# Four small edits around two attentions: low halves on another engine, an order of copies, fillers, and the order of queries

## Chip, cores and metric

One Trainium2 chip, all 8 cores. Each core holds an eighth of the tokens as "its own" and computes everything else it needs itself; the cores don't talk to each other. The time is the device time of the slowest core, in microseconds. The engines are TensorE (PE; PEld is its weight load), VectorE (DVE), ScalarE (ACT), GpSimd (POOL) and SyncE (SP, here only DMA).

## The reference

`x` is 1024 tokens by 128, the context 6404 rows by 128. Four residual blocks follow one another:

```
x = x + tanh(g_xattn[0]) * slot_attention(layernorm(x), ctx)   # 3 iterations, GRU update
x = x + tanh(g_ffn[0])   * experts0(layernorm(x))              # 64 experts, top 8, one shared
x = x + tanh(g_xattn[1]) * cross_attention(layernorm(x), ctx)  # 16 heads of 64
x = x + tanh(g_ffn[1])   * experts1(layernorm(x))              # 8 experts, soft weights
```

In an iteration of the slot attention the softmax runs over the 1024 slots for each context row, and then each slot averages the context rows by these weights:

```
scores = (q_proj @ k_proj.T) * SCALE
attn = softmax(scores, axis=-2)                       # over the slots
attn = attn / (sum(attn, axis=-1) + EPS)              # over the context rows
slots = gru_cell(attn @ v_proj, slots, ...)
```

So all 1024 slots are needed in the first two iterations; in the third a core needs only the sums of its own 128 slots.

## The kernel before

**Slot attention** (`slot_attention`, L568 to L1042). Three passes (`it` 0, 1, 2) over the 51 tiles of 128 context rows (`UT` = 51). Products are made of 16-bit halves: a "high" half and what is left, the "low" half. For tile `j`:

- PE: `scores(j)`, six matmuls of 512 columns (L678 to L680).
- DVE: `shift(j)`, the maximum over the 1024 slots (L941) and its negative (L944).
- ACT: `exps(j)` (L825), the exponentials with their sum.
- DVE: the reciprocal of the sum (L952). ACT: `rows_high(j)`, the row times the reciprocal, rounded to 16 bits (L831, tile `slot_vh`). Then the low half `slot_vl`.
- POOL: the low half of the exponentials (L917; in the third pass L903 for even `j`, and DVE's L955 for odd ones).
- PE: `values(j)`, three products into the accumulators: L701 (high by high), L705 (needs `slot_vl`), L712 (needs the low exponentials).

In passes 0 and 1 (`own` false) all eight slot tiles are accumulated (24 matmuls), and `slot_vl` is one instruction of DVE (L962). In pass 2 (`own` true) one slot tile is accumulated (3 matmuls), and `slot_vl` is two instructions of POOL for every `j`: L907 into a single buffer `v32`, then L910. The engines' orders are the order of the Python loops; each engine runs its own list in order and waits for semaphores.

Beside this the kernel turns the layer-normed context rows for the later cross attention: PE turns a tile into PSUM (`turn_ln`, L721 and L722), and in passes 0 and 1 DVE copies it out (`turned_ln`, L969) every second step, 23 times in each pass, behind the L962 of its step. In pass 2 ACT does the copying, five times.

At the end of pass 2 PE has no more scores to compute, and runs matmuls on zeros (`keep_awake`, L61, 512 columns each) between its real work: three after `values(j)` for the last tiles, five after the last. The products of a gate that need only the old slots (`early_gates`, L733) stand ahead of `values(49)` and `values(50)`. After the loop: denominators and averages on DVE (L996 to L1002), the turn of the averages (L780), the gate products (L733), the sigmoids on ACT, then ten fillers (`AWAKE_GATES`, L794) while POOL, ACT and DVE finish the GRU. The new slots come from DVE's L1022; PE turns them (L796), and DVE adds them to `x` (L1041).

**OwnNorm** (L1045 to L1082) is the layer norm of the core's own 128 rows ahead of each of the other three blocks: nine fillers on PE (`AWAKE`), while DVE and ACT make the normed rows (L1067 last); then PE turns them (L1074) and ACT copies them (L1082).

**Cross attention** (`cross_attention`, L1367 on). The 16 heads run in five groups of 1, 3, 4, 4 and 4. Ahead of the main loop each head's query is one product (L1459, two instructions of PE in the trace for one fp32 matmul, of 128 columns each). For the first head PE also makes the products of its query with all keys, 13 "uses" of a side bank (L1473), and DVE takes the maximum of each (L1605). There are three side banks: use `i` waits until DVE has read use `i - 3`. After the 13 maxima come DVE's `spread` (L1623, L1624), PE's `shift` (L1482), DVE's L1608, ACT's L1551, DVE's L1630, and then the main loop's first scores. ACT copies each group of queries out of PSUM twice (L1546) once the whole group is there (`qk_ps`), and PE's main loop starts only after all five (`q0_done`).

Of the kernel before, what the change touches and what calls it, by code (L numbers as in the profile page):

```python
# [44 lines left out]
def top(ap):  # L45

    return ap.bitcast(BF16).rearrange("p (n b) -> p b n", b=2)[:, 1, :]
# [520 lines left out]
def slot_attention(k, scope, sq):  # L568
# [10 lines left out]
    def cut(j):  # L579
# [8 lines left out]

    s_ready, nb_ready, exp_done, el_ready, rec_ready, vh_ready, vl_ready, pv_done, m_dve, v32_ready = (
        k.sem(f"sm_{n}") for n in ("s", "nb", "exp", "el", "rec", "vh", "vl", "pv", "dve", "v32"))  # L590
    den_ready, zn_pool, zn_act, nz_ready, acc_done, gh_ps = (k.sem(f"sg_{n}") for n in ("den", "zn_pool", "zn_act", "nz", "acc", "gh_ps"))
# [5 lines left out]
    ACC = 4  # L597
    acc = [ps[:, ACC + i // 3, (D + 1) * (i % 3):(D + 1) * (i % 3) + D + 1] for i in range(TT)]
    AWAKE, AWAKE_GATES, AWAKE_LAST = 9, 10, 5

    GR, GZ, GN, GH = 0, 2, 4, 6
# [45 lines left out]
    with nc.Block() as block:  # L647
        @block.tensor
        def _(pe):
            for it in range(NITER):  # L650
# [45 lines left out]
                def values(j):  # L696
# [5 lines left out]
                    for i in tiles(it):  # L702
                        if i == 0:
                            pe.wait_ge(vl_ready, n0 + j + 1)
                        pe.matmul(acc[i], top(e[:, q, tile(i)]), vl[:, q, :], start=False, stop=False, skip_group_check=True)  # L705
# [87 lines left out]
                pe.wait_ge(z_ready, gates_before(it) + 1)  # L793
                keep_awake(k, pe, GZ, AWAKE_GATES)  # L794
            pe.wait_ge(slots_ready, 2 * NITER + 1)
# [84 lines left out]
        def _(pool):  # L880
            for it in range(NITER):
# [13 lines left out]
                for j in range(UT):  # L895
                    q = j % R
                    if own:
# [3 lines left out]
                        if j % 2 == 0:  # L901
                            pool.wait_ge(exp_done, n0 + j + 1)
                            pool.tensor_tensor(el[:, q, 0:TO], e[:, q, 0:TO], top(e[:, q, 0:TO]), ALU.subtract).then_inc(el_pool, 1)  # L903
                        if j:
                            pool.wait_ge(vl_ready, n0 + j)
# [23 lines left out]
        def _(dve):  # L929
            m_chain, g_chain = Chain(dve, m_dve), Chain(dve, g_dve)  # L930
            for it in range(NITER):
# [14 lines left out]
                def scaled(j):  # L946
# [10 lines left out]
                    if cut(j):  # L957
                        at = slice(0, cut(j))
                        dve.tensor_tensor(el[:, q, at], e[:, q, at], top(e[:, q, at]), ALU.subtract)
                    dve.wait_ge(rec_ready, n0 + j + 1)  # L960
                    dve.wait_ge(vh_ready, n0 + j + 1)
# [3 lines left out]
                def turned_ln(n):  # L965
                    if n is None:
# [3 lines left out]
                                      1.0, None, ALU.mult).then_inc(nt_done, 1)  # L970

                ahead = 2 if own else 1
                for j in range(ahead):
                    shift(j)
                for j in range(UT):
                    if own:
                        scaled(j)
                    if j + ahead < UT:
                        shift(j + ahead)
                    if not own:  # L980
                        scaled(j)
                        turned_ln(ln_tile(it, j - 4))

# [61 lines left out]
class OwnNorm:  # L1045
# [22 lines left out]

    AWAKE = 9

# [296 lines left out]
def cross_attention(k, scope):  # L1367
# [84 lines left out]
    with nc.Block() as block:  # L1452
        @block.tensor
        def _(pe):
            norm.tensor(pe, NORM_BANK)
            pe.wait_ge(norm.ready, norm.use)
            def queries(n):
                for i, h in enumerate(HEAD_GROUPS[n]):
                    ins = pe.matmul(ps[:, Q_BANK + n, tile(i)], k.wqk_h[:, h, :], k.xo_t[:, :], start=True, stop=True)  # L1459
                ins.then_inc(qk_ps, 1)  # L1460

            queries(0)

# [52 lines left out]
            for i, use in enumerate(first_uses):  # L1516
                side(use)
                if i >= NSIDE - 1 and i - NSIDE + 2 < NG:
                    queries(i - NSIDE + 2)
                elif i >= NSIDE:  # L1520

                    pe.wait_ge(q0_done, 1)
                    keep_awake(k, pe, Q_BANK, AWAKE if use == first_uses[-2] or use == first_uses[-1] else 1)

# [180 lines left out]
```

## Time and profile before

| what | us |
|---|---|
| median of 3 runs (lowest to highest) | 847.11 (845.66 to 848.94) |
| the profiled execution, its own time | 848.4 |
| its span, slowest core (core 3) | 846.7 |
| spans of the eight cores | 840.4 to 846.7 |
| pass 0, from its first scores to the start of its last values | 48.4 to 192.2 |
| pass 2, last values to the turn of the new slots | 454.8 to 460.0 |
| first experts' layer, its first product to its last | 463.5 to 481.9 |
| queries and first maxima | 485.8 to 496.2 |

Times in the rows are microseconds from the start of the span of core 3. A row of the timeline is one instruction, or several of the same line merged (`x8`); its second number is from the start of the first to the end of the last. `[0.54 <-ACT slot_vh L831]` means that the engine was idle for 0.54 us before it and which instruction released it. Matmuls are pipelined, so one that shows 0.38 us lets the next start much earlier: the pace is read from the starts.

### The profile page before, as it was taken

The numbers are of one execution on the slowest core, as the hardware profiler recorded it, in microseconds if no ns is written. First come the engines' busy times: TensorE is split into PE (matmuls) and PEld (weight loads), VectorE is DVE, ScalarE is ACT, GpSimd is POOL, SyncE is SP. The second block draws the span as 40 slices with busy tenths as digits, with TensorE's granted clock in tenths as the row PEclk, the third lists the DMA queues.
The fourth block names the chain that finished last, engine by engine and source line by source line (L and its number), as shares of the span: only waits on it lengthen the run. The fifth ranks groups of instructions, "written<-read, shape, count | busy, mean of one in ns | idle before, by whom it ended". The sixth has DMA issues, their size and how long they took to land. (4 is left out here: it accounts for less than half of the span.)

```text
span 846.7 us, 16680 instructions; the slowest of 8 cores (840.4 to 846.7 us)
## 1 busy us (share of the span) xinstructions
PE 809.7 (96%) x6147; PEld 491.8 (58%) x6147; DVE 551.5 (65%) x1247; ACT 473.8 (56%) x959; POOL 493.4 (58%) x584
## 2 busy tenths in 40 slices
PE   3689999999999999999998999999999999999998
PEld 1557777774677777645444667555444444444458
DVE  5867777785777777679995387873765376421133
ACT  4865666666556666579997545335333433444441
POOL 3448888871788888338884036445445544555520
PEclk9999999999999999999999999999999999999999
DMA  8900000000000000000001600000000000000000
GB/s 211 293 17 2 2 2 2 2 1 1 2 2 1 2 2 2 2 0 2 1 2 59 241 2 2 0 1 1 1 1 1 1 0 2 1 1 1 0 1 4
DMA packets 11265, 18.37 MB, mean 22 GB/s; under 512 B 944, under 2 KB 10672, under 8 KB 10800
## 3 DMA queue, kind: packets, MB, share of 16 engines
q1 hardware_dynamic: 11184, 17.32, 6.8%
q8 instruction: 48, 0.79, 0.4%
q14 instruction: 33, 0.27, 0.1%
HBM read 17.25 MB, written 0.07 MB: 20 GB/s over the span
## 5 line engine op out<-in xcount | busy, mean ns | idle before, releaser
L1583 POOL TENSOR_TENSOR x_exps_lo<-x_exps 128x512 f16<-128x512 f32 (+2 forms) x204 | 171.0, 841 | 181.0 <-ACT x_exps L1567 141.4
L1567 ACT ACTIVATE x_exps<-ps 128x512 f32<-128x512 f32 (+2 forms) x255 | 130.2, 512 | 181.0 <-PE ps L1500 180.5
L917 POOL TENSOR_TENSOR slot_exps_lo<-slot_exps 128x1024 f16<-128x1024 f32 (+1 forms) x102 | 189.0, 1853 | 61.7 <-ACT slot_exps L825 61.6
L941 DVE TENSOR_REDUCE slot_mx<-ps 128x1 f32<-128x1024 f32 x153 | 185.8, 1214 | 7.2 <-PE ps L680 5.9
L825 ACT ACTIVATE slot_exps<-ps,slot_nb 128x1024 f32<-128x1024 f32 x153 | 168.6, 1102 | 11.2 <-DVE slot_nb L944 9.9
L1605 DVE TENSOR_REDUCE run_max<-ps 128x1 f32<-128x512 f32 (+1 forms) x208 | 130.5, 666 | 51.8 <-PE ps L1473 49.6
L831 ACT ACTIVATE slot_vh<-ctx_rows,slot_rec 128x129 f16<-128x129 f32 x153 | 61.6, 403 | 106.3 <-DVE slot_rec L952 106.3
L678 PE MATMUL ps<-slot_qh,ctx_rms_t_hi 128*128 128x512 f16 x302 | 115.5, 383 | 3.3 <-ACT slot_exps L825 3.1
L679 PE MATMUL ps<-slot_ql,ctx_rms_t_hi 128*128 128x512 f16 x302 | 115.4, 382 | 0.0
L680 PE MATMUL ps<-slot_qh,ctx_rms_t_lo 128*128 128x512 f16 x302 | 115.3, 382 | 0.0
L962 DVE SCALAR_TENSOR_TENSOR slot_vl<-ctx_rows,slot_rec,slot_vh 128x129 f16<-128x129 f32 x102 | 59.2, 580 | 54.2 <-ACT slot_vh L831 54.2
L1596 DVE TENSOR_TENSOR x_exps_lo<-x_exps 128x512 f16<-128x512 f32 (+1 forms) x51 | 33.3, 652 | 83.9 <-PE ps L1512 73.0
L1509 PE MATMUL ps<-x_exps,ctx_ln_rows 128*128 128x512 bf16 (+2 forms) x255 | 87.5, 343 | 0.0
L1510 PE MATMUL ps<-x_exps,ctx_ln_rows 128*128 128x512 bf16 (+2 forms) x255 | 87.1, 341 | 0.0
L1500 PE MATMUL ps<-q_shifted_hi,ctx_ln_t 128*128 128x512 f16 (+2 forms) x255 | 85.7, 336 | 0.0
L1512 PE MATMUL ps<-x_exps_lo,ctx_ln_rows 128*128 128x512 f16 (+2 forms) x255 | 85.3, 334 | 0.2 <-POOL x_exps_lo L1583 0.2
L1499 PE MATMUL ps<-q_shifted_lo,ctx_ln_t 128*128 128x512 f16 (+2 forms) x255 | 85.5, 336 | 0.0
L1498 PE MATMUL ps<-q_shifted_hi,ctx_ln_t 128*128 128x512 f16 (+2 forms) x255 | 85.3, 335 | 0.1
L705 PE MATMUL ps<-slot_vl,slot_exps 128*128 128x129 f16 x851 | 73.8, 222 | 1.4 <-POOL slot_vl L910 1.0
L701 PE MATMUL ps<-slot_vh,slot_exps 128*128 128x129 f16 x851 | 73.6, 222 | 0.1
L712 PE MATMUL ps<-slot_vh,slot_exps_lo 128*128 128x129 f16 x851 | 73.6, 221 | 0.0
L1473 PE MATMUL ps<-ctx_ln_t,q_hi 128*128 128x512 f16 (+1 forms) x208 | 69.3, 372 | 1.0 <-ACT q_hi L1546 0.5
(250 smaller groups left out, 1199.1 us busy)
## 6 DMA issues: line engine op xcount, KB each, us to landing
ffn_w<-in_ffn_w SPq DMA_DIRECT2D x1, 6144.0 KB, 22.2
ffn_w<-in_ffn_w SPq DMA_DIRECT2D x1, 4224.0 KB, 21.4
ctx_rows<-in_ctx SPq DMA_DIRECT2D x1, 1024.0 KB, 11.5
ctx_rows<-in_ctx SPq DMA_DIRECT2D x1, 896.0 KB, 10.1
ctx_rows<-in_ctx SPq DMA_DIRECT2D x1, 768.0 KB, 6.7
slot_w<-in_slot_w SPq DMA_DIRECT2D x1, 576.0 KB, 9.7
x_rows<-in_x SPq DMA_DIRECT2D x1, 512.0 KB, 6.5
ctx_rows<-in_ctx SPq DMA_DIRECT2D x1, 512.0 KB, 8.8
```

What stands on the lines that cost most here:

```text
L678: pe.matmul(o, k.pth[:, tile(j)], qh[:, half(h)], start=True, stop=False)
L679: pe.matmul(o, k.pth[:, tile(j)], ql[:, half(h)], start=False, stop=False)
L680: ins = pe.matmul(o, k.ptl[:, tile(j)], qh[:, half(h)], start=False, stop=True)
L825: act.activation(e[:, j % R, :].rearrange("p (h n) -> p h n", h=2), ps[:, b:b + 2, :], ACT.Exp, bias=nb[:, j % R, :], accum_out=sums[:, j ...
L917: pool.tensor_tensor(el[:, q, at], e[:, q, at], top(e[:, q, at]), ALU.subtract).then_inc(el_ready, 1)
L941: m_chain(dve.tensor_reduce(mx[:, q, :], ps[:, b:b + 2, :], AX.XY, ALU.max))
L1500: pe.matmul(o, k.n_t[:, j, 1, :], qh[:, b, w], start=False, stop=True).then_inc(s_ready, 1)
L1509: pe.matmul(o, k.n_rows[:, j, 0, :], eh, start=j == 0, stop=False)
L1510: pe.matmul(o, k.n_rows[:, j, 1, :], eh, start=False, stop=False)
L1567: act.activation(e[:, u % R, 0:w], ps[:, u % NSB, 0:w], ACT.Exp).then_inc(exp_done, 1)
L1583: pool.tensor_tensor(el[:, q, 0:w], e[:, q, 0:w], top(e[:, q, 0:w]), ALU.subtract).then_inc(pool_low, 1)
L1605: dve.tensor_reduce(runmax[:, h, g:g + 1], ps[:, bank(use), 0:keys], AX.X, ALU.max).then_inc(side_free, 1)
```

## The change

1. In passes 0 and 1, DVE's copy of the turned tile (`turned_ln`) moves from behind the low rows (L962) to between the reciprocal (L952) and the low rows. In the last two tiles of a pass, where DVE also makes a part of the low exponentials, it stands behind that part.
2. In pass 2, the low rows of the last three tiles (`j` = 48, 49, 50) are made by DVE in one instruction, `own_rows_low`, and no longer by POOL in two. They count in a semaphore of their own, `vl_last`. DVE makes those of tile `j - 1` after its work of step `j`.
3. Six fillers instead of ten at the end of pass 2 (`AWAKE_OWN`), and eight instead of nine in each of the three norms.
4. The queries are made two heads at a time, behind the uses 2 to 8 of the side banks (one behind use 9), and no longer a group of three or four behind each of the uses 2 to 5. The single fillers behind the uses 6 to 9 go.

```diff
+    AWAKE_OWN = 6
     AWAKE, AWAKE_GATES, AWAKE_LAST = 9, 10, 5
+
+    OWN_CUT = UT - 3
...
                         if i == 0:
-                            pe.wait_ge(vl_ready, n0 + j + 1)
+                            late = max(0, j - OWN_CUT + 1) if own else 0
+                            pe.wait_ge(vl_ready, n0 + j + 1 - late)
+                            if late:
+                                pe.wait_ge(vl_last, late)
...
-                keep_awake(k, pe, GZ, AWAKE_GATES)
+                keep_awake(k, pe, GZ, AWAKE_OWN if own else AWAKE_GATES)
...
+                        if j >= OWN_CUT:
+                            continue
                         if j:
                             pool.wait_ge(vl_ready, n0 + j)
...
                         dve.tensor_tensor(el[:, q, at], e[:, q, at], top(e[:, q, at]), ALU.subtract)
+                    turned_ln(ln_tile(it, j - 4))
                     dve.wait_ge(rec_ready, n0 + j + 1)
                     dve.wait_ge(vh_ready, n0 + j + 1)
...
+                def own_rows_low(j):
+                    q = j % R
+                    dve.wait_ge(rec_ready, n0 + j + 1)
+                    dve.wait_ge(vh_ready, n0 + j + 1)
+                    dve.scalar_tensor_tensor(out=vl[:, q, :], in0=k.rows[:, j, :], scalar=rec[:, q, :],
+                                             in1=vh[:, q, :], op0=ALU.mult, op1=ALU.subtract).then_inc(vl_last, 1)
...
                     if not own:
                         scaled(j)
-                        turned_ln(ln_tile(it, j - 4))
+                    elif j > OWN_CUT:
+                        own_rows_low(j - 1)
+                if own:
+                    own_rows_low(UT - 1)
...
-    AWAKE = 9
+    AWAKE = 8
...
-            queries(0)
+            def query(h):
+                n = [h in hs for hs in HEAD_GROUPS].index(True)
+                ins = pe.matmul(ps[:, Q_BANK + n, tile(h - HEAD_GROUPS[n][0])], k.wqk_h[:, h, :], k.xo_t[:, :], start=True, stop=True)
+                if h == HEAD_GROUPS[n][-1]:
+                    ins.then_inc(qk_ps, 1)
+
+            query(0)
...
                 side(use)
-                if i >= NSIDE - 1 and i - NSIDE + 2 < NG:
-                    queries(i - NSIDE + 2)
+                h = 2 * (i - NSIDE) + 3
+                if NSIDE - 1 <= i and h < HEADS:
+                    query(h)
+                    if h + 1 < HEADS:
+                        query(h + 1)
```

## Rows read from the trace of the kernel before

**Rows 1.** The page of the profile: busy time, share and instructions of each engine.

```profile
PE 809.7 (96%) x6147; PEld 491.8 (58%) x6147; DVE 551.5 (65%) x1247; ACT 473.8 (56%) x959; POOL 493.4 (58%) x584
```

**Rows 2.** Busy time by stretches of core 3, in the first pass: us busy and instructions of each engine, granted clock, DMA.

```profile
96.00:108.00 12.00, 12.00 (x145) 9.12 (x144) 9.34 (x20) 7.38 (x16) 9.61 (x10) 1.00 0.01 2
```

**Rows 3.** Timeline of all engines, one step of the first pass: start us, us, engine, line, operation, tiles, count, idle before.

```profile
102.51 1.89 POOL L917 TENSOR_TENSOR slot_exps_lo<-slot_exps 128x1024 f16<-128x1024 f32 x1 [0.84 <-ACT slot_exps L825]
...
103.26 0.41 ACT L831 ACTIVATE slot_vh<-ctx_rows,slot_rec 128x129 f16<-128x129 f32 x1 [0.83 <-DVE slot_rec L952]
...
103.77 0.78 DVE L962 SCALAR_TENSOR_TENSOR slot_vl<-ctx_rows,slot_rec,slot_vh 128x129 f16<-128x129 f32 x1 [0.54 <-ACT slot_vh L831]
...
104.48 0.41 DVE L969 TENSOR_SCALAR ctx_ln_t<-ps 128x256 f16<-128x256 f32 x1
...
104.70 0.62 PE L705 MATMUL ps<-slot_vl,slot_exps 128*128 128x129 f16 x8
```

**Rows 4.** All instructions of L962: duration min/median/max in ns, first and last start.

```profile
L962 DVE SCALAR_TENSOR_TENSOR slot_vl<-ctx_rows,slot_rec,slot_vh x102: 344/484/1383, 53.3 to 352.3; 128x129 f16<-128x129 f32 x102
```

**Rows 5.** Timeline of the end of the third pass (own rows only).

```profile
452.32 0.74 ACT L831 ACTIVATE slot_vh<-ctx_rows,slot_rec 128x129 f16<-128x129 f32 x2
...
452.86 0.41 POOL L910 TENSOR_TENSOR slot_vl<-slot_v,slot_vh 128x129 f16<-128x129 f32 x1 [0.19 <-ACT slot_vh L831]
...
453.23 0.39 POOL L903 TENSOR_TENSOR slot_exps_lo<-slot_exps 128x128 f16<-128x128 f32 x1
...
453.32 0.23 PE L705 MATMUL ps<-slot_vl,slot_exps 128*128 128x129 f16 x1 [0.16 <-POOL slot_vl L910]
...
453.45 0.81 PE L61 MATMUL ps<-zero_h 128*128 128x512 f16 x3
...
454.10 0.39 PE L733 MATMUL ps<-slots_t,slot_w 128*128 128x128 f32 x2
...
454.77 0.23 PE L705 MATMUL ps<-slot_vl,slot_exps 128*128 128x129 f16 x1 [0.23 <-POOL slot_vl L910]
...
454.84 0.22 PE L712 MATMUL ps<-slot_vh,slot_exps_lo 128*128 128x129 f16 x1
```

**Rows 6.** Timeline of the gates of the third pass and the turn of the own rows.

```profile
455.89 0.14 PEld L780 LDWEIGHTS ps<-ident,slot_exps 128*128 128x128 f32 x1 [0.25 <-DVE slot_exps L1002]
455.98 0.27 PE L780 MATMUL ps<-ident,slot_exps 128*128 128x128 f32 x1
...
457.82 2.33 PE L61 MATMUL ps<-zero_h 128*128 128x512 f16 x10 [0.27 <-ACT slot_exps L873]
...
458.99 0.29 DVE L1022 TENSOR_TENSOR slots_t<-ps,slot_exps 128x128 f32<-128x128 f32 x1
...
459.99 0.27 PE L796 MATMUL ps<-ident,slots_t 128*128 128x128 f32 x1
```

**Rows 7.** Timeline of the norm ahead of the second attention.

```profile
483.19 2.10 PE L61 MATMUL ps<-zero_h 128*128 128x512 f16 x9 [1.08 <-PEq L1182]
...
484.52 0.34 DVE L1067 TENSOR_SCALAR n_rows<-x_rows,n_sc 128x128 f32<-128x128 f32 x1
...
485.12 0.27 PE L1074 MATMUL ps<-ident,n_rows 128*128 128x128 f32 x1
```

**Rows 8.** Timeline of the queries and the first thirteen maxima.

```profile
487.14 3.11 DVE L1605 TENSOR_REDUCE run_max<-ps 128x1 f32<-128x512 f32 x5 [2.28 <-PE ps L1473]
...
488.26 1.05 PE L1459 MATMUL ps<-x_own_t,wqk_heads 128*128 128x128 f32 x8
...
490.25 0.38 PE L1473 MATMUL ps<-ctx_ln_t,q_hi 128*128 128x512 f16 x1
...
490.67 0.69 DVE L1605 TENSOR_REDUCE run_max<-ps 128x1 f32<-128x512 f32 x1 [0.41 <-PE ps L1473]
...
491.78 4.01 DVE L1605 TENSOR_REDUCE run_max<-ps 128x1 f32<-128x512 f32 x7 [0.41 <-PE ps L1473]
...
492.21 0.72 ACT L1546 ACTIVATE ffn_w<-ps,q_gain_scale 128x512 f32<-128x512 f32 x1
```

More of the change, by code:

```diff
@@ L587, in slot_attention @@
     n32 = k.sb("ctx_ln_f32", [P, D], FP32, scope)
-    s_ready, nb_ready, exp_done, el_ready, rec_ready, vh_ready, vl_ready, pv_done, m_dve, v32_ready = (
-        k.sem(f"sm_{n}") for n in ("s", "nb", "exp", "el", "rec", "vh", "vl", "pv", "dve", "v32"))
+    s_ready, nb_ready, exp_done, el_ready, rec_ready, vh_ready, vl_ready, vl_last, pv_done, m_dve, v32_ready = (
+        k.sem(f"sm_{n}") for n in ("s", "nb", "exp", "el", "rec", "vh", "vl", "vl_last", "pv", "dve", "v32"))
     den_ready, zn_pool, zn_act, nz_ready, acc_done, gh_ps = (k.sem(f"sg_{n}") for n in ("den", "zn_pool", "zn_act", "nz", "acc", "gh_ps"))
@@ L1456, in _ @@
             pe.wait_ge(norm.ready, norm.use)
[L1457 to L1460, printed above, removed]
-            queries(0)
+            def query(h):
[4 more added lines that the diff above has]
+            query(0)
             def side(use):
```

## The prediction

> **What bounds the kernel now.** I read the page first. TensorE is busy for 96% of the span, the next engine for 65% [rows 1]. So the end is set by TensorE's list: an edit pays only where TensorE stands still, or runs fillers, for something that the edit brings earlier. Then the busy time by stretches: in the middle of pass 0 TensorE is busy for 12.00 of 12.00 us at a granted clock of 1.00, that is 2.4 GHz, while VectorE has 9.34 [rows 2]. Then the timeline at the four places that the edits touch, always with one question: which instruction did TensorE's next real product wait for, and what ends right after it.
>
> **Edit 1, copies ahead of the low rows: 0.** In a step of pass 0 VectorE idles 0.54 us for ScalarE's high rows, makes the low rows (0.78), and then copies (0.41, of which the next instruction overlaps a part) [rows 3]. The edit puts the copy into that idle time: it would start with 0.54 us to go and needs 0.41, so the low rows start when they did and the next maximum some 0.3 to 0.4 earlier. There are 46 such steps, so VectorE gains up to 46 x 0.41 = 19 us of room. What is that worth? TensorE takes the low rows at 104.70, and they are ready at 103.77 + 0.78 = 104.55 [rows 3]; it doesn't wait now, there or anywhere in that stretch [rows 2]. Room on an engine ahead of a full one is worth nothing: 0. Can it cost? The copy could wait for TensorE's turn, but that stands two loop steps back, ahead of the maximum just taken; so no. Bounds: 0 below, and above a gain of 19 us if all copies were on the path, against which the full TensorE row speaks.
>
> The 0.78 has a reason that matters for edit 2. GpSimd's low exponentials run from 102.51 to 104.40, and the low rows that began at 103.77 end 0.15 after that [rows 3]; the same instruction takes 344 ns at its shortest, 484 in the middle and 1383 at its longest [rows 4]. It is held while GpSimd runs. The Trainium skill (SBUF — State Buffer, section "SBUF: two separate sides") says that a VectorE instruction with two SBUF inputs and a GpSimd instruction that reads SBUF exclude each other over a shared port pair, the one that starts first keeping it to its end. The trace agrees: 103.77 to 104.55 against 104.40.
>
> **Edit 2, the last three low rows on VectorE: -0.51.** Before, the chain at the end of pass 2 is GpSimd's. ScalarE's two last high rows are made from 452.32 to 453.06, the first ready at about 452.72 (0.41 each, the second overlapping); GpSimd ends the low rows of tile 49 at 452.86 + 0.41 = 453.27, makes low exponentials until 453.62, then two instructions for tile 50, and TensorE's L705 of tile 50 starts at 454.77 [rows 5]. After: VectorE has nothing left but the reciprocals. Tile 49: high rows 452.72, about 0.10 until VectorE starts (103.67 to 103.77 [rows 3]), 0.344 for the instruction [rows 4], so 453.16, and L705 follows 0.05 later at 453.21 instead of 453.32. From there TensorE's own list runs: 0.13 to the three fillers, 0.65 for them, 0.22 for the early gate, then L701, L705 and L712 of tile 50 with 0.06 between them [rows 5]. That is 453.21 + 0.13 + 0.65 + 0.22 + 0.12 = 454.33 for L712, which now starts at 454.84 [rows 5]: 0.51 gained. The low rows of tile 50 are ready at 453.50 and no longer wait for anything. What is late next is TensorE itself, by its fillers. Everything behind (denominators, averages, turn, gates) starts from L712 and moves along. GpSimd's only work there, the low exponentials of tile 50 (0.39 [rows 5]), moves forward to right behind the exponentials; if it holds VectorE for its whole length, the gain falls to 0.12 to 0.17. Bounds: a gain of 0.6, and a loss of 0.5, were the instruction held for its longest 1.383; there is no GpSimd instruction of such length in this place, so I take 0.51.
>
> By the rule of the Trainium skill's SBUF page the hold is decided by who starts first: low exponentials at about 452.45 would be through at 452.85 and delay VectorE's 452.82 by a few hundredths; the sum would be the same to 0.05.
>
> **Edit 3, fillers: -0.57 and -0.34.** Ten fillers from 457.82 take (2.33 - 0.81) / (10 - 3) = 0.217 each (the 0.81 of three [rows 5]), so the last lets TensorE go at 459.99, exactly where L796 starts; the slots that it turns are ready at 458.99 + 0.29 = 459.28 [rows 6]. With six, TensorE is free at 459.12. The slots are then what it waits for: 0.05 to the weight load and 0.09 from there to the matmul (455.89 and 455.98 [rows 6]), so 459.42, 0.57 earlier. Bounds 0.45 to 0.6. In the norm, nine fillers from 483.19 end at 485.14 and L1074 starts at 485.12; its rows are ready at 484.52 + 0.34 = 484.86 [rows 7]. With eight, TensorE is free at 484.92 and the product starts at 484.86 + 0.14 = 485.00: 0.12. There are three norms; at the last the rows are later by 0.02, so 0.34 in all. Bounds 0 (should the load need the filler's slot) to 0.36. What the fillers cover is the clock. After the change TensorE idles 0.3 us before L796; it idles 1.08 us ahead of the norm's fillers today, and what follows runs at the fast pace (nine in 2.10) [rows 7]. I cost that at nothing.
>
> **Edit 4, queries two by two: -1.01.** Here the path is VectorE's thirteen maxima. Five in a row take 3.11, one 0.69, so the pace is (3.11 - 0.69) / 4 = 0.605. They start at 487.14, stand for 0.41 ahead of 490.67 and again ahead of 491.78, because TensorE puts four queries (eight instructions, 1.05 with the tail) between two uses [rows 8]. Without a stand the thirteenth starts at 487.14 + 12 x 0.605 = 494.40; now it starts at 491.78 + 6 x 0.605 = 495.41: 1.01. Does TensorE feed that? A query is two instructions of 0.11 each ((1.05 - 0.27) / 7), so a use with two queries takes 0.22 + 0.44 = 0.66, a little more than 0.605. Use 3 can start once use 0 is read, 487.14 + 0.69 + 0.05 = 487.88; a use reaches VectorE 0.42 after its start (490.25 to 490.67 [rows 8]), so 488.30 against 488.96 when VectorE wants it. The lead of 0.66 shrinks by 0.055 per use and is still 0.33 at use 9, after which no queries follow. What is late next? The last group of queries is done at about 492.3 instead of 491.4, and ScalarE copies it in 0.7 + 0.7, so 493.9 instead of 492.9 (492.21 + 0.72 [rows 8]); nobody wants it before the shift at about 495.3. Bounds: 0.6 (TensorE's pace rules from use 3 on) to 1.01.
>
> **Sum.** 0 + 0.51 + 0.57 + 0.34 + 1.01 = 2.43 us. The profiled execution took 848.4 (span 846.7), 1.3 above the median of the runs; it would take 846.0, and the median 847.11 becomes 844.7. That is 0.29%, under the 0.5% that a measurement of this kernel can tell from no change.
>
> **Rivals.**
>
> (a) Only the queries and the ten fillers pay: GpSimd's low exponentials hold the low rows (0.15 instead of 0.51), and the norms give nothing. 0.15 + 0.57 + 0.8 = 1.5, so 845.6. For it: the median of 484 against the 344 that I used [rows 4]. Against: both of GpSimd's neighbours there are gone.
>
> (b) The room on VectorE is worth something after all: low rows are ready only 0.15 us before TensorE takes them [rows 3], so on a core where they come 0.25 later TensorE would wait 0.10 in each of the 46 steps, which the edit gives back. 46 x 0.10 = 4.6, with the rest 7.0: 840.1. Against: TensorE is full through the stretch [rows 2].
>
> (c) Slower: TensorE's clock falls to 1.2 GHz. The place is the end of pass 2, where four fillers go and 0.3 us of idleness comes before L796, with more just after it; the first experts' layer would then start at half speed. One us of full-speed work takes two at that level, so it costs one: from 2.43 us of such work on the kernel is slower than before. The layer is 18.4 us long (463.5 to 481.9) and TensorE is on its path throughout, so all of it would cost 18, and a third 6.1: 850.8. Against: the gap of 1.08 us without a fall [rows 7].
>
> (d) Nothing arrives at the end, because at each place something else ends at the same time: 847.1. The weakest place for this is edit 4, where ScalarE's copies end 1.4 before they are wanted, so it isn't likely.
>
> **How the numbers follow.** The forecast (a gain of 1.9 to 2.8) 0.64; (a) 0.18; (b) 0.06; (c) 0.04; (d) 0.08. The runs before lie 3.3 us apart, so a median of a few carries about 1 us. Eight in ten: from 842.4 (the forecast's 2.8, and a low median) to 847.4 ((d), and (a) with a high one). Faster by over 0.5% means under 842.9: all of (b) and a small share of the forecast by that scatter, 0.12. Slower by over 0.5% means above 851.3: part of (c), 0.03. Within: 0.85.
>
> **What would show it.** at the end of pass 2, L701, L705 and L712 of tile 50 on one another without a gap; L796 about 0.14 us after the end of L1022; L1074 about 0.14 after L1067; thirteen maxima of VectorE in one unbroken row, and 1.0 us less from the first to L1623; passes 0 and 1 of the same length to 0.3 us, with VectorE's idle time moved from ScalarE's high rows to TensorE's scores. The prediction is wrong if the passes 0 and 1 get shorter, if low rows on VectorE take over 0.5 us at the end of pass 2, or if the granted clock is lower behind 459 than before.

## The result, and the profile after

The median is 845.13 us, against 847.4 for the kernel before in the same comparison (17 executions of each). The ratio is 0.9973, with a 95% interval of 0.9964 to 0.9981: a gain of 2.3 us, between 1.6 and 3.1. In some executions of either kernel a die shows a lower granted clock over long stretches, 0.81, and takes 2% and more longer; the ratio leaves these out, and every stretch given from here on is read on cores that don't show it (before, cores 4 to 7; after, all eight). The forecast was 844.7 and a gain of 2.4. The profiled execution took 846.1 us, its span 844.4.

A third of a per cent can't be located in whole times. So the span is cut at the starts of instructions that both kernels have:

| stretch | before | after | forecast of the gain |
|---|---|---|---|
| passes 0 and 1 (first zero product of pass 0 to the last of the eight L692 products of pass 1) | 305.4 | 305.3 | 0 |
| pass 2, from there to its last product | 99.3 | 98.8 | 0.51 |
| gates and GRU, until `x` is updated | 5.46 | 4.86 | 0.57 |
| norm and first experts' layer | 22.23 | 22.13 | 0.12 |
| norm ahead of the cross attention, to the first query | 3.23 | 3.13 | 0.12 |
| first query to the largest maximum | 10.06 | 9.01 | 1.01 |
| the rest of the cross attention | 321.8 | 321.8 | 0 |
| norm ahead of the last experts' layer | 3.23 | 3.13 | 0.10 |
| last experts' layer | 22.2 | 22.2 | 0 |
| all of it | 793.0 | 790.5 | 2.43 |

L692 is the high-by-high product of the last values of a pass, L689 before; the expectations below call this place "the first last-value product". The same cut on all eight cores of the kernel after gives 790.4 to 790.6. What lies ahead of pass 0 varies far more than that: it began at 44.7 to 51.7 us on the eight cores of the profiled execution after. That is why core 2 is the slowest there: it was the latest to begin (51.7), not the slowest to work. All cuts of the experiments leave this start out.

The page of the kernel after; its second line answers to [rows 1], the last to [rows 4]. Columns of the groups: number, total us and mean ns | idle time before them and what ended it.

```profile
span 844.4 us, 16635 instructions; the slowest of 8 cores (837.5 to 844.4 us)
PE 804.8 (95%) x6116; PEld 490.8 (58%) x6136; DVE 559.6 (66%) x1250; ACT 473.5 (56%) x959; POOL 493.6 (58%) x578
...
L971 DVE SCALAR_TENSOR_TENSOR slot_vl<-ctx_rows,slot_rec,slot_vh 128x129 f16<-128x129 f32 x102 | 64.5, 632 | 39.3 <-ACT slot_vh L837 39.3
```

TensorE is still the engine that is busy throughout; L971, the low rows of passes 0 and 1, is the old L962. The timeline of core 2 after, by place: one step of pass 0 [rows 3], the end of pass 2 [rows 5], the turn of the slots [rows 6], the norm [rows 7], the queries [rows 8].

```profile
106.31 0.41 DVE L978 TENSOR_SCALAR ctx_ln_t<-ps 128x256 f16<-128x256 f32 x1
...
106.42 0.40 ACT L837 ACTIVATE slot_vh<-ctx_rows,slot_rec 128x129 f16<-128x129 f32 x1 [1.38 <-DVE slot_rec L960]
...
106.93 0.36 DVE L971 SCALAR_TENSOR_TENSOR slot_vl<-ctx_rows,slot_rec,slot_vh 128x129 f16<-128x129 f32 x1 [0.22 <-ACT slot_vh L837]
...
107.46 1.22 DVE L949 TENSOR_REDUCE slot_mx<-ps 128x1 f32<-128x1024 f32 x1 [0.17 <-PE ps L683]
...
107.71 0.62 PE L711 MATMUL ps<-slot_vl,slot_exps 128*128 128x129 f16 x8
...
453.69 0.74 ACT L837 ACTIVATE slot_vh<-ctx_rows,slot_rec 128x129 f16<-128x129 f32 x2
...
453.95 0.40 POOL L909 TENSOR_TENSOR slot_exps_lo<-slot_exps 128x128 f16<-128x128 f32 x1 [1.94 <-ACT slot_exps L831]
...
454.18 0.70 DVE L985 SCALAR_TENSOR_TENSOR slot_vl<-ctx_rows,slot_rec,slot_vh 128x129 f16<-128x129 f32 x2 [0.20 <-ACT slot_vh L837]
...
454.68 0.22 PE L711 MATMUL ps<-slot_vl,slot_exps 128*128 128x129 f16 x1 [0.19 <-DVE slot_vl L985]
...
454.79 0.81 PE L61 MATMUL ps<-zero_h 128*128 128x512 f16 x3
...
455.44 0.38 PE L739 MATMUL ps<-slots_t,slot_w 128*128 128x128 f32 x2
...
455.72 0.22 PE L711 MATMUL ps<-slot_vl,slot_exps 128*128 128x129 f16 x1
455.77 0.22 PE L718 MATMUL ps<-slot_vh,slot_exps_lo 128*128 128x129 f16 x1
...
458.75 1.47 PE L61 MATMUL ps<-zero_h 128*128 128x512 f16 x6 [0.27 <-ACT slot_exps L879]
...
459.92 0.29 DVE L1041 TENSOR_TENSOR slots_t<-ps,slot_exps 128x128 f32<-128x128 f32 x1
...
460.27 0.33 PE L802 MATMUL ps<-ident,slots_t 128*128 128x128 f32 x1
460.64 0.35 DVE L1060 SCALAR_TENSOR_TENSOR x_rows<-ps,tanh_gates,x_rows 128x128 f32<-128x128 f32 x1 [0.42 <-PE ps L802]
...
483.42 1.89 PE L61 MATMUL ps<-zero_h 128*128 128x512 f16 x8 [1.08 <-PEq L1201]
...
484.75 0.35 DVE L1086 TENSOR_SCALAR n_rows<-x_rows,n_sc 128x128 f32<-128x128 f32 x1
485.15 0.14 PEld L1093 LDWEIGHTS ps<-ident,n_rows 128*128 128x128 f32 x1 [0.34 <-DVE n_rows L1086]
485.15 0.33 PE L1093 MATMUL ps<-ident,n_rows 128*128 128x128 f32 x1
485.57 0.28 ACT L1101 ACTIVATE x_own_t<-ps 128x128 f32<-128x128 f32 x1
...
487.27 7.60 DVE L1628 TENSOR_REDUCE run_max<-ps 128x1 f32<-128x512 f32 x13 [2.18 <-PE ps L1493]
```

Four things to see. The copy L978 now lies beside ScalarE's high rows. In the tail nothing waits any more for GpSimd's low rows of tile 50, and L711 and L718 of tile 50 (455.72, 455.77) follow on TensorE's own list. The slots are turned at 460.27, 0.06 after they are made (459.92 + 0.29 = 460.21); before, they lay 0.71 us (459.28 to 459.99 [rows 6]). And thirteen maxima form one unbroken row of 7.60 us.

### The profile page after: what moved, and what is told of

Same layout as the page of the kernel before. It is cut to its first block and busy times, and to the rows that moved or that the text cites. A ratio compares the mean times of both kernels' runs of the same rounds, so it can differ in the third digit from the quotient of the medians.

```text
span 844.4 us, 16635 instructions; the slowest of 8 cores (837.5 to 844.4 us)
## 1 busy us (share of the span) xinstructions
PE 804.8 (95%) x6116; PEld 490.8 (58%) x6136; DVE 559.6 (66%) x1250; ACT 473.5 (56%) x959; POOL 493.6 (58%) x578
## 5 line engine op out<-in xcount | busy, mean ns | idle before, releaser
L949 DVE TENSOR_REDUCE slot_mx<-ps 128x1 f32<-128x1024 f32 x153 | 185.9, 1215 | 13.6 <-PE ps L683 10.2
L971 DVE SCALAR_TENSOR_TENSOR slot_vl<-ctx_rows,slot_rec,slot_vh 128x129 f16<-128x129 f32 x102 | 64.5, 632 | 39.3 <-ACT slot_vh L837 39.3
L1530 PE MATMUL ps<-x_exps,ctx_ln_rows 128*128 128x512 bf16 (+2 forms) x254 | 86.7, 341 | 1.2
L1529 PE MATMUL ps<-x_exps,ctx_ln_rows 128*128 128x512 bf16 (+2 forms) x236 | 80.1, 339 | 0.0
L711 PE MATMUL ps<-slot_vl,slot_exps 128*128 128x129 f16 x851 | 73.6, 221 | 1.1 <-DVE slot_vl L985 0.5
L704 PE MATMUL ps<-slot_vh,slot_exps 128*128 128x129 f16 x851 | 73.1, 221 | 0.1
L718 PE MATMUL ps<-slot_vh,slot_exps_lo 128*128 128x129 f16 x851 | 73.1, 221 | 0.0
```

Of the source, the lines that this page charges most:

```text
L949: m_chain(dve.tensor_reduce(mx[:, q, :], ps[:, b:b + 2, :], AX.XY, ALU.max))
L1530: pe.matmul(o, k.n_rows[:, j, 1, :], eh, start=False, stop=False)
```

## The experiments

Twelve kernels ran. They are compared by the stretches of the table above and not by whole times.

### The four edits, each alone

Each kernel is the kernel before with one of the four edits of the change and nothing else, so the diffs are the four parts of the one shown above.

First the copies (edit 1).

> The kernel before with edit 1 alone (the copies ahead of the low rows). Theory (TensorE's list is the bound of passes 0 and 1, the copies only shift VectorE's idle time): from the first zero product of pass 0 to the first last-value product of pass 1 it takes 305.4 us on a core whose clock stays at 2.4 GHz, as before (305.4) and as in the changed kernel (305.3); no stage changes by over 0.1. Rival (VectorE's room is worth something): that stretch is shorter by 0.5 to 4.6.

Then the last three low rows on VectorE (edit 2).

> The kernel before with edit 2 alone (three low rows on VectorE in pass 2). Theory (the last low rows were GpSimd's chain): from ScalarE's last two high rows to the last product of the pass 2.08 instead of 2.52 us, so the stretch from the last values of pass 1 to there is 98.8 to 98.9 instead of 99.3; nothing else moves. Rival (part of the 0.45 comes from the other edits): less than 0.3.

Then the fillers (edit 3).

> The kernel before with edit 3 alone (six fillers instead of ten, eight instead of nine). Theory: from the last product of pass 2 to the adding of the slots 4.9 instead of 5.5 us, the three norms 0.1 shorter each, the last layer unchanged; granted clock 1.00 behind it. Rival (clock): the first experts' layer takes over 22.2 us between the two additions to x.

Then the queries (edit 4).

> The kernel before with edit 4 alone (queries two by two). Theory: thirteen maxima in one unbroken row of 7.6 us, from the first query to the largest of the maxima 9.0 instead of 10.0 us, the main loop behind it unchanged at 321.8. Rival (ScalarE's copies of the queries, later by 1.0, take the gain back): 9.0 to the maxima, but the first scores of the main loop come less than 0.5 earlier.

Measured, with a dash where a stretch was as before:

| | passes 0, 1 | pass 2 | until `x` updated | norms and layer | first query to maximum | all |
|---|---|---|---|---|---|---|
| before | 305.3 to 305.4 | 99.3 to 99.4 | 5.46 | 22.23, 3.23, 3.23 | 10.06 | 792.9 to 793.1 |
| copies alone | 305.3 to 305.6 | - | - | - | - | 792.8 to 793.2 |
| low rows alone | - | 98.8 to 98.9 | - | - | - | 792.3 to 792.8 |
| fillers alone | - | - | 4.86 | 22.13, 3.13, 3.13 | - | 791.9 to 792.3 |
| queries alone | - | - | - | - | 9.01 | 791.7 to 791.9 |

Each edit moves its own stretch and no other, and the gains add: about 0, 0.5, 0.9 to 1.0 and 1.1 make 2.5, which is what all four together give. So no edit needs another, and none takes from another. Rival (d), (b), and (a) for its low rows, fall here.

### Why the low rows gave 0.44 and not 0.51: two waits

From the start of the two last high rows to the start of the last product it took 2.52 us before (452.32 to 454.84 [rows 5]) and 2.08 after (453.69 to 455.77). TensorE takes L711 of tile 49 at 454.68, 0.15 after VectorE ended it (454.18 + 0.35 = 454.53); the forecast had 0.05. In that place TensorE has two semaphores to wait for, `vl_ready` (long met) and `vl_last`. This kernel waits only for the second:

```diff
-                            pe.wait_ge(vl_ready, n0 + j + 1 - late)
                             if late:
                                 pe.wait_ge(vl_last, late)
+                            else:
+                                pe.wait_ge(vl_ready, n0 + j + 1)
```

> The changed kernel, where TensorE waits for one semaphore ahead of the low products of the last three tiles, not for two (the second had long been met). In the changed kernel L711 starts 0.14 to 0.15 us after VectorE's low rows end, and L705 of before 0.05 after GpSimd's. Theory (the second wait costs the 0.1): L711 of tile 49 starts 0.05 after the low rows end, and the last product of pass 2 comes 0.1 earlier than in the changed kernel (1.98 instead of 2.08 from ScalarE's high rows). Rival (VectorE's write is seen later than GpSimd's): still 0.14 and 2.08.

Its timeline, core 4 (from L704 on the line numbers are one higher than in the kernel after):

```profile
450.06 0.73 ACT L838 ACTIVATE slot_vh<-ctx_rows,slot_rec 128x129 f16<-128x129 f32 x2
...
450.55 0.70 DVE L986 SCALAR_TENSOR_TENSOR slot_vl<-ctx_rows,slot_rec,slot_vh 128x129 f16<-128x129 f32 x2 [0.20 <-ACT slot_vh L838]
...
450.96 0.23 PE L712 MATMUL ps<-slot_vl,slot_exps 128*128 128x129 f16 x1 [0.17 <-DVE slot_vl L986]
...
452.07 0.22 PE L719 MATMUL ps<-slot_vh,slot_exps_lo 128*128 128x129 f16 x1
```

L712 starts at 450.96, 0.06 after VectorE's 450.55 + 0.35 = 450.90. So the 0.05 of the forecast was right for one wait, and a second wait, though met for long, costs 0.09. All eight cores of each kernel say the same to 0.002 us: 0.147 with two waits, 0.057 with one (and 0.056 before, behind GpSimd). The tail is 452.07 - 450.06 = 2.01, 0.07 shorter than after. On the whole stretch this is at the edge of what can be read (98.8 in both).

### Which of the three tiles matters

The one-wait kernel with only tile 50 on VectorE:

```diff
-    OWN_CUT = UT - 3
+    OWN_CUT = UT - 1
```

> The changed kernel with VectorE making the low rows of tile 50 alone (and one wait as in the run before). Theory (the low rows of tile 49 come from either engine at the same time, only those of tile 50 were late): 2.1 us from the high rows to the last product, as with three tiles. Rival (GpSimd's freedom counts for tile 49 and the low exponentials of tile 50): 2.3 to 2.5, near the kernel before.

Its timeline, core 3:

```profile
447.01 0.74 ACT L838 ACTIVATE slot_vh<-ctx_rows,slot_rec 128x129 f16<-128x129 f32 x2
...
447.85 0.36 DVE L986 SCALAR_TENSOR_TENSOR slot_vl<-ctx_rows,slot_rec,slot_vh 128x129 f16<-128x129 f32 x1 [0.54 <-ACT slot_vh L838]
447.92 0.54 POOL L910 TENSOR_TENSOR slot_exps_lo<-slot_exps 128x128 f16<-128x128 f32 x1
...
448.01 0.23 PE L712 MATMUL ps<-slot_vl,slot_exps 128*128 128x129 f16 x1 [0.16 <-POOL slot_vl L919]
...
449.12 0.22 PE L719 MATMUL ps<-slot_vh,slot_exps_lo 128*128 128x129 f16 x1
```

The tail is 449.12 - 447.01 = 2.11, against 2.01 with three tiles and one wait. L712 of tile 49 comes 1.00 after the high rows (448.01 - 447.01), made by GpSimd; before it was 1.00 (453.32 - 452.32 [rows 5]), and after, by VectorE and two waits, 0.99 (454.68 - 453.69). So in the change as it stands tile 49 gave 0.01, because the second wait ate what VectorE won there, and tile 50 gave nearly all: with tile 50 alone the tail is 2.11, with all three and two waits 2.08. Moving the other two tiles was worth 0.10 with one wait and 0.03 with two.

Here too the hold of [rows 3] can be seen from its other side: GpSimd's low exponentials, 0.40 elsewhere in pass 2, took 0.54 when they began at 447.92, inside VectorE's 447.85 to 448.21. On cores 0, 1, 2 and 6 it is 0.54 as well.

### Is VectorE's room in passes 0 and 1 real

Edit 1 moved no time. Two theories give that: the room is real but VectorE isn't the bound, or the copy only moved an idle time about. Doubling the copies tells them apart: each `turned_ln` gets a second copy, into a spare tile, in the kernel before and in the kernel after.

```diff
+                    if n:
+                        dve.wait_ge(spare_done, n)
+                    dve.tensor_scalar(spare[:, :, :], ps[:, ln_bank(it), 0:2 * P].rearrange("p (a n) -> p a n", a=2),
+                                      1.0, None, ALU.mult).then_inc(spare_done, 1)
                     dve.tensor_scalar(k.n_t[:, n, :, :], ...
```

> The kernel before, with each turned tile of passes 0 and 1 copied a second time by VectorE into a spare tile (46 more instructions of 0.41). Theory: VectorE's loop with the copy behind the low rows takes 5.39 us for two steps, TensorE's 5.43, so the next 0.33 us doesn't fit: 0.2 to 0.3 more in each of 46 pairs of steps, 9 to 14 us on the stretch of 305.4. Rival (VectorE has room anyway): 305.4.

> The changed kernel with the same second copy, ahead of the low rows like the first. Theory: the first copy now lies in VectorE's idle time, so the second takes the room that this made: 305.4 plus at most 3 us. Rival (the place of the copy makes no room): as much slower as the kernel before with a second copy, 9 to 14 us.

| | passes 0 and 1 | all |
|---|---|---|
| before | 305.4 | 793.0 |
| before, copies doubled | 316.8 to 317.1 | 804.1 to 804.5 |
| after | 305.3 | 790.5 |
| after, copies doubled | 306.0 to 306.1 | 790.9 to 791.1 |

Before, 46 more copies cost 11.6 us, 0.25 each; after, 0.7. The views of busy time by stretches, core 0 of each, first of the doubled kernel before (length, us of PE, weight load, DVE, ACT and POOL with the number of instructions, then granted clock, DMA share and rate):

```profile
60.00:180.00 120.00, 119.73 (x1307) 84.65 (x1305) 95.59 (x210) 70.85 (x147) 98.08 (x85) 1.00 0.01 2
```

```profile
60.00:180.00 120.00, 119.92 (x1365) 88.35 (x1364) 103.85 (x220) 74.13 (x155) 104.81 (x89) 1.00 0.01 2
```

The second is the doubled kernel after. Against its 1365 matmuls in 120.00 us the doubled kernel before issues 1307, 4% fewer, although it shows as busy 119.73 us of them. That is a trap for whoever reads a bound from the busy share alone. (The stretch has to be long: in stretches of 12 us the kernel before itself shows anything from 131 to 147, by where a step begins.) The waits show it too (total us, number, longest us):

```profile
PEld ps L702 <- ACT slot_vh L832: 9.6, 45, 0.6
```

Nearly every pair of steps, 45 times, TensorE's weight load stands for the high rows, 0.21 us on average and 0.6 at most; they are late since VectorE's reciprocal is. So edit 1 makes about 11 us of room in VectorE, and it is worth nothing to this kernel, as TensorE sets the pace.

### What the fillers hold up

Rival (c) was a fall of the clock. The change takes away seven fillers, four at the end of pass 2 and one in each norm; these kernels take away all that it left in these places, together and by place.

```diff
-    AWAKE_OWN = 6
+    AWAKE_OWN = 0
...
-    AWAKE = 8
+    AWAKE = 0
```

> The changed kernel without any filler at the end of pass 2 and in the three norms. TensorE then does nothing from about 458.7 to 463.8 but one turn of a tile. Theory of rival (c) of the prediction (fillers hold the clock, and their loss is paid in the layer behind): granted clock down to 1.2 GHz behind the norms, the first experts' layer 3 us or more longer than 22.1 between the two additions to x, and the last layer too. Other theory (fillers do nothing at this length of gap): all stages as in the changed kernel, 22.1 and 22.2, since neither the slots nor the normed rows wait for a filler any longer.

The first edit alone:

> The changed kernel without the six fillers at the end of pass 2; the norms keep their eight. The run without any filler lost 2 to 3 us in the first experts' layer and 1.0 to 1.4 us between the first query and the maxima, where products ran at half pace. Theory (the norm's fillers are enough to hold the clock, as 2.1 us of them stand right ahead of the layer): no loss, 22.1 and 9.0, all stages as in the changed kernel. Rival (the gap at the end of pass 2 is what lets the clock fall): 1 to 3 us lost in the first experts' layer, none later.

The second edit alone:

> The changed kernel with the six fillers at the end of pass 2, but none in the three norms. Theory (the norms' fillers hold the clock): the loss of the run without any filler, 2 to 3 us in the first experts' layer, about 1.0 to 1.4 between the first query and the maxima and 1.5 or more in the last layer. Rival (both are needed together): 22.1 in the first experts' layer, losses only behind the other two norms.

| fillers, end of pass 2 / norms | norm and first layer | first query to maximum | last layer | all |
|---|---|---|---|---|
| 10 / 9 (before) | 22.23 | 10.06 | 22.2 | 793.0 |
| 6 / 8 (after) | 22.13 | 9.01 | 22.2 | 790.5 |
| 0 / 8 | 22.1 to 25.1 | 9.01 | 22.2 | 790.6 to 793.6 |
| 6 / 0 | 23.8 to 25.3 | 10.1 to 10.35 | 23.7 to 23.8 | 794.7 to 796.6 |
| 0 / 0 | 24.1 to 25.3 | 10.0 to 10.3 | 23.7 to 23.8 | 794.9 to 796.9 |

With six and eight fillers the first layer took 22.13 on each of the 34 cores of the six kernels that have these numbers. Without the norms' eight it is longer on every core, and so are the queries and the last layer.

Busy time by stretches of the kernel with none, core 2 (columns as above, the granted clock behind the five engines):

```profile
458.00:460.00 2.00, 0.00 (x0) 0.00 (x0) 1.16 (x6) 0.94 (x3) 0.10 (x1) 1.00 1.16 295
460.00:464.00 4.00, 3.35 (x6) 1.74 (x7) 1.79 (x9) 1.58 (x4) 0.00 (x0) 0.55 0.71 246
464.00:468.00 4.00, 4.00 (x8) 1.63 (x7) 1.39 (x2) 0.81 (x2) 0.00 (x0) 0.60 1.12 381
```

TensorE has no matmul in 458 to 460, and the granted clock is 0.55 and 0.60 in the next eight microseconds, the lower of its two levels, 1.2 GHz, for most of them. The first products of the layer, eight of 512 columns each (L1126, the same in both kernels), take 6.47 us against 3.65 on core 2 of the kernel after (the second line):

```profile
461.55 6.47 PE L1126 MATMUL ps<-ffn_w,x_own_t 128*128 128x512 f32 x8
...
464.05 3.65 PE L1126 MATMUL ps<-ffn_w,x_own_t 128*128 128x512 f32 x8
```

The Trainium skill (TensorE: Matmul & The Clock Gate, section "What's actually happening") says that a block of the hardware watches how busy TensorE has been and halves its clock when it was not. The trace agrees, with 0.55 behind the empty stretch.

With the norms' eight fillers but none at the end of pass 2, the cores part. A stretch of that kernel on core 3, in which the norm's fillers end and the layer begins:

```profile
462.00:466.00 4.00, 3.63 (x9) 1.70 (x8) 1.53 (x8) 0.87 (x3) 0.00 (x0) 0.50 1.19 393
```

and the same place on core 4 of the same execution, which is 4 us ahead (its `x` is updated at 455.58, that of core 3 at 459.57):

```profile
458.00:462.00 4.00, 3.58 (x11) 1.77 (x11) 2.56 (x10) 2.08 (x5) 0.00 (x0) 1.00 0.82 356
```

Both run the same program. One fell to 0.50, the other stayed at 1.00. Of cores 2 to 7 four fell, at a cost of 1.3 to 3.0 us in the layer. The cheap one is core 2, where the slow stretch lay earlier and took most of its toll from the norm's fillers themselves, eight in 2.97 us instead of 1.89, and was over before the layer began; its eight L1126 took 3.67 as they should:

```profile
455.25 2.97 PE L61 MATMUL ps<-zero_h 128*128 128x512 f16 x8 [0.70 <-PEq L650]
...
459.29 3.67 PE L1126 MATMUL ps<-ffn_w,x_own_t 128*128 128x512 f32 x8
```

I had expected the norm's fillers to be enough by themselves; that theory fell, and its rival held. The time is that of the slowest core, so a fall on any one of eight may be paid: some fillers at the end of pass 2 are needed, and six were enough. Whether fewer are wasn't tried.

### A version with one wait and no fillers ahead of tile 50

In the tail TensorE's own list is now what is late, with three fillers ahead of the last tile. This kernel is the one-wait kernel without them:

```diff
-                        ... 1 if j + LEAD < UT else 3 if j < UT else AWAKE_LAST)
+                        ... 1 if j + LEAD < UT else 3 if j < UT - 1 else 0 if j < UT else AWAKE_LAST)
```

> The changed kernel with one wait for the last low rows and without the three fillers ahead of the last tile of pass 2 (they now are what is late there, 0.65). Theory: the low rows of tile 50 are ready 0.35 after those of tile 49, so the last product comes 0.1 + 0.6 = 0.6 to 0.7 earlier: 98.1 to 98.3 from the last values of pass 1, and 3.0 us under the kernel before, ratio 0.9964. Rival: the waits inside the tail take it back, 98.8 and a ratio of 0.9973.

```profile
450.03 0.74 ACT L838 ACTIVATE slot_vh<-ctx_rows,slot_rec 128x129 f16<-128x129 f32 x2
...
450.93 0.23 PE L712 MATMUL ps<-slot_vl,slot_exps 128*128 128x129 f16 x1 [0.17 <-DVE slot_vl L986]
...
451.06 0.44 PE L740 MATMUL ps<-slots_t,slot_w 128*128 128x128 f32 x2
...
451.39 0.22 PE L712 MATMUL ps<-slot_vl,slot_exps 128*128 128x129 f16 x1
451.44 0.22 PE L719 MATMUL ps<-slot_vh,slot_exps_lo 128*128 128x129 f16 x1
```

That is its timeline, core 4. The tail is 451.44 - 450.03 = 1.41 instead of 2.08, pass 2 takes 98.2 to 98.3 instead of 98.8, and all of it 789.8 to 789.95 instead of 790.5. The gain of about 0.65 stays to the end, and the first layer takes 22.13 as after, so the clock doesn't fall on cores 2 to 5. Its fastest execution took 843.92 us, with a mean granted clock of 0.994 to 0.998 on all eight cores; the fastest of the kernel before on that chip took 846.10. One execution gives no interval, so it isn't shown on whole times that this version is faster than the change; on the stages it is by about 0.65 us.

## Why the prediction was right, and where it was off

**Edit 1: forecast 0, measured 0.** Passes 0 and 1 take 305.3 instead of 305.4. As it said, VectorE's idle time moved. Waits of VectorE (total us, number, longest us), the first two lines before and the others after:

```profile
DVE slot_vl L962 <- ACT slot_vh L831: 54.2, 98, 0.9
...
DVE slot_mx L941 <- PE ps L680: 5.9, 10, 3.1
```

```profile
DVE slot_vl L971 <- ACT slot_vh L837: 39.3, 98, 0.9
...
DVE slot_mx L949 <- PE ps L683: 10.2, 32, 4.6
```

Before, VectorE waited 54.2 us for the high rows in those 98 waits and 5.9 in 10 for the scores. So 14.9 us of the one wait are gone. In their place all the idle time ahead of the maximum grew from 7.2 to 13.6 us by the groups of the page, and the low rows themselves from 61.0 us (cores 4 to 7; 59.2 on core 3) to 64.5: those of the steps without a copy now start earlier inside GpSimd's instruction, and are held for longer. So of the 14.9 us some 3.5 went into that hold and made no room. That doubling the copies costs 0.7 us after and 11.6 before shows that the other 11 did.

How long the hold lasts can be read on all 102 low rows of the kernel before (core 3), by how far ahead of the end of GpSimd's running instruction they begin:

| begun ahead of GpSimd's end by | number | takes | ends behind GpSimd's end by |
|---|---|---|---|
| no GpSimd instruction running | 4 | 0.34 to 0.35 | |
| 0.04 to 0.20 us | 21 | 0.35 to 0.39 | 0.15 to 0.32 |
| 0.21 to 1.23 us | 77 | 0.36 to 1.38 | 0.14 to 0.15 |

So it is hardly held (0.04 us at most) if GpSimd ends within its first 0.20 us, and else it ends 0.15 behind GpSimd. The other seven cores and all eight after show the same. The prediction had only the 0.15 of one step.

Rival (b) fell: no core gets shorter. The 0.15 us of slack that it went by is near the 0.16 that a second copy found free (0.41 less 0.25), but the greater part of what TensorE then waited for was the high rows and not the low ones, so that nearness may be luck.

**Edit 2: forecast 0.51, measured 0.44 (2.52 to 2.08); a term of the sum was mis-sized.** The step that failed is "L705 follows 0.05 later at 453.21 instead of 453.32". With two waits it follows 0.15 later, and comes 0.99 after the high rows instead of the 0.89 that was forecast (453.21 - 452.32); from there on all went by TensorE's list as worked out, in 1.09 instead of 1.12, and VectorE's instruction took 0.344 by the forecast and 0.353 to 0.356 by the source view of its line:

```profile
L985 DVE SCALAR_TENSOR_TENSOR slot_vl<-ctx_rows,slot_rec,slot_vh x3: 353/354/356, 452.8 to 454.5; 128x129 f16<-128x129 f32 x3
```

The waits that an edit adds to an instruction were counted for what they wait for, and not for what a met wait costs. The forecast also had GpSimd's low exponentials come ahead of VectorE and delay it by a few hundredths. They ran from 453.95 to 454.35 and VectorE began at 454.18, inside them, and took 0.35 all the same: rival (a)'s hold of its whole length did not come. By the table above it couldn't: VectorE began 0.17 ahead of GpSimd's end, and up to 0.20 costs next to nothing.

The Trainium skill (SBUF — State Buffer, section "SBUF: two separate sides") has the one that starts first keep the shared ports to its end. Had VectorE been held until 454.35 with its whole 0.35 behind that, it would have ended at 454.70; it ended at 454.53. Read on the start and the end of the profile's rows, then, the rule gives a hold that isn't there, and the rows decide: what GpSimd holds back seems to be no more than the last 0.15 us of VectorE's instruction.

**Edit 3: forecast 0.57 and 0.34, measured 0.59 and 0.30.** From the start of the fillers to VectorE's addition to `x` it took 2.48 before and 1.89 after (458.75 to 460.64). In each norm the start of the fillers and the first product behind the norm are 0.09 to 0.10 nearer (2.57 to 2.48 ahead of the queries), where 0.12 was forecast. The step is "the product starts at 484.86 + 0.14 = 485.00: 0.12", and two errors in it nearly cancel. The product starts 0.05 behind the rows (484.75 + 0.35 = 485.10, 485.15) and not 0.14, so from the first filler it comes 0.20 earlier (485.12 - 483.19 = 1.93 [rows 7], 485.15 - 483.42 = 1.73). But L1093 now takes 0.33 where L1074 took 0.27 [rows 7], and ScalarE follows its end 0.09 later and no longer 0.04: half of the 0.20 is lost again. L802 does the same, 0.33 against 0.27 [rows 6]. In both places the weight load now starts with the product and no longer 0.20 ahead of it, under a filler; that this is what makes the product longer is likely and was not tested. The load and ScalarE's copy in the norm, before:

```profile
484.92 0.14 PEld L1074 LDWEIGHTS ps<-ident,n_rows 128*128 128x128 f32 x1
...
485.43 0.28 ACT L1082 ACTIVATE x_own_t<-ps 128x128 f32<-128x128 f32 x1
```

That the fillers' cover was cheap to lose proved right for the seven that went and wrong for all: rival (c)'s mechanism is in this kernel, in this place, somewhere between six fillers and none, at 1.3 to 3.0 us and not the 6.1 that it was priced at.

**Edit 4: forecast 1.01, measured 1.05 (10.06 to 9.01).** From the first maximum to the end of the thirteenth it was 491.78 + 4.01 - 487.14 = 8.65 before [rows 8] and is 7.60. Of the 1.05, twice 0.41 are the stands; most of the rest is that a maximum with a stand behind it holds VectorE for its whole 0.69, while in the row the next one starts 0.598 after it began. The forecast had 0.605 for that pace, so the thirteenth was to start 7.26 after the first and starts 7.18 after it; before it had 8.27, which was 8.23. (The thirteenth has 260 columns and not 512 and takes 0.42, so the length of the row divided by thirteen isn't the pace.) TensorE's lead held to the end. From the largest maximum to the end of the cross attention it takes 321.8 us in both, so nothing waited for the later copies of the last queries.

**The sum.** 2.43 forecast, 2.5 on the stages, 2.3 (1.6 to 3.1) by the ratio of whole times. That the sum is this near is in part luck: edit 2 gave 0.07 less and the norms 0.04 less than forecast, the gates 0.02 and the queries 0.04 more, and passes 0 and 1 some 0.07 that lie within their spread from core to core. The prediction also held that a gain under 0.5% can't be told from none; with 17 executions of each the interval is 0.2 to 0.4%, and it was.

## What to carry to other kernels

Where one engine is full, price an edit only at the places where that engine stands still or runs fillers; such places, each read from one timeline, gave 2.5 us and 19 us of copies moved elsewhere gave none. Add up small edits only after asking of each what is late next: here none shared a path, so they simply added. When an edit adds a semaphore to an instruction that is on the path, price the wait itself, even if it is always met; and try a filler's removal on all cores, as one core that keeps its clock says nothing of the next.

## What the runs showed of the hardware

- A second semaphore wait that is already met, ahead of a matmul, cost 0.09 us on all eight cores (0.147 against 0.057 from VectorE's end to the product).
- In one execution of one program TensorE's granted clock stayed at 1.00 on two cores and fell to 0.50 on four, at a cost of 1.3 us where the slow stretch fell on fillers and of 3.0 where it fell on the layer.
- VectorE and GpSimd held one another in both directions (0.78 instead of 0.35 in pass 0 [rows 3], 0.54 instead of 0.40 for GpSimd in the tail with one tile). VectorE's low rows ended 0.15 us behind GpSimd's instruction in 77 of 102 cases, and were held by 0.04 us at most where they began 0.20 us or less ahead of its end.
- Moving VectorE's low rows earlier made them longer, 61.0 to 64.5 us for 102, since more of each lay inside GpSimd's instructions.
- A TensorE that waits can still show 119.73 of 120.00 us busy. The number of matmuls, 1307 against 1365, told it.
- A product of the fp32 turn took 0.33 us with its weight load right ahead of it and 0.27 with the load under a filler.
- The start of pass 0 lay between 44.7 and 51.7 us on the eight cores of one execution, three times the gain of the whole change.
